# First context and keys ahead of a first x that is loaded by rows and turned on TensorE, with the first q in two parts

### Which function is being tuned?

```python
q = einsum('bsd,hdk->bhsk', layernorm(x), Wq)
k = einsum('bsd,hdk->bhsk', ctx, Wk)
v = einsum('bsd,hdk->bhsk', ctx, Wv)
p = softmax(where(mask == 0, -inf, q @ k.T / sqrt(32)))
x = x + (p @ v as rows of 512) @ Wo.T
x = x + mole(relu(mole(layernorm(x), W1, ...)), W2, ...)
```

### What was edited?

The first x is loaded by rows only, four loads of 128 rows, and TensorE turns each (`turn_first`) into a PSUM bank, from which ScalarE and VectorE make the two parts. The first q comes in two halves of 256 rows (`H`); the second half stands in unit 0's list. The first keys are split once into `k_parts` and then copied to their eight places by ScalarE (4), VectorE (2) and GpSimd (2). The context is loaded and split in two halves, one of them on GpSimd. The third keys move from unit 0's list to unit 1's, ahead of M 2. The third key weights (`wk` 2) are split inside unit 0's lists, no longer ahead of the loop. One row statistic more (of `stats` 0, 1) is taken ahead of the loop.

```diff
-BEFORE = [("M", 0), ("K", 0), ("Q", 0, 0, WHOLE)]
+BEFORE = [("M", 0), ("K", 0), ("H", 0)]
 PLAN = {
-    0: [("M", 1), ("K", 1), ("K", 2)],
-    1: [("M", 2)],
+    0: [("H", 1), ("M", 1), ("K", 1)],
+    1: [("K", 2), ("M", 2)],
 PREPARE_HI = {
-    0: [("wq", 1), ("wk", 3)],
+    0: [("wk", 2), ("wq", 1), ("wk", 3)],
 PREPARE_LO = {
-    0: [("centre", 1), ("stats", 0, 1), ("wq", 1), ("stats", 0, 2)],
+    0: [("centre", 1), ("stats", 0, 2), ("wq", 1)],
 POWERS = {
-    0: [("stats", 0, 1), ("stats", 0, 2)],
+    0: [("stats", 0, 2)],
 POOL = {
-    0: [("key1",)],
+    0: [("wk", 2), ("key1",)],
-WARM = [6, 11, 0, 10]
+WARM = [6, 10, 4]
...
 # loads
-                sp.dma_start(ctx_raw[:, LO, :, :], ctx).then_inc(loaded["ctx"], 16)
+                sp.dma_start(ctx_raw[:, LO, 0:2, :], ctx[:, 0:2, :]).then_inc(loaded["ctx0"], 16)
+                sp.dma_start(ctx_raw[:, LO, 2:C, :], ctx[:, 2:C, :]).then_inc(loaded["ctx1"], 16)
                 sp.dma_start(wk_raw[:, 0, LO, :, :], Wk[:, 0, :, :]).then_inc(loaded["wk0"], 16)
-                for c in range(C):
-                    sp.dma_start(xT_raw[:, LO, c, :], xT[0, :, c, :]).then_inc(xT0_loaded[c], 16)
                 sp.dma_start(xrow0[:, 0, 0:D], x_rows[0, :, 0, :]).then_inc(x0_loaded[0], 16)
+                sp.dma_start(xrow0[:, 1, 0:D], x_rows[0, :, 1, :]).then_inc(x0_loaded[1], 16)
+                sp.dma_start(xrow0[:, 2, 0:D], x_rows[0, :, 2, :]).then_inc(x0_loaded[2], 16)
+                sp.dma_start(xrow0[:, 3, 0:D], x_rows[0, :, 3, :]).then_inc(x0_loaded[3], 16)
...
 # TensorE
+                def turn_first(s):
+
+                    pe.wait_ge(x0_loaded[s], 16)
+                    if s >= 2:
+                        pe.wait_ge(wlo["xT"], s - 1)
+                    for c in range(C):
+                        last = pe.transpose(p_bank[s % 2][:, c * P:(c + 1) * P], xrow0[:, s, c * P:(c + 1) * P],
+                                            ident[:, :])
+                    last.then_inc(x_turned, 1)
...
+                stage(("K", 0))
                 pe.wait_ge(constants, 2)
-                for n, a in enumerate(BEFORE[1:]):
-                    stage(a)
-                    if n < 2:
-                        warm(WARM[2 + n])
+                turn_first(0)
+                turn_first(1)
+                stage(("H", 0))
+                turn_first(2)
+                turn_first(3)
+                warm(WARM[2])
...
 # VectorE, ahead of the loop
-                prepare(("ctx",))
+                prepare(("wq", 0))
+                prepare(("ctx", 1))
                 prepare(("wk", 0))
-                prepare(("wq", 0))
-                for c in range(C):
-                    prepare(("xT", 0, c))
+                prepare(("turned", 0))
+                prepare(("turned", 1))
                 take(("K", 0))
+                place_first_keys()
+                take(("H", 0))
                 prepare(("stats", 0, 0))
-                take(("Q", 0, 0, WHOLE))
+                prepare(("turned", 2))
+                prepare(("turned", 3))
                 prepare(("mask", 0))
+                prepare(("stats", 0, 1))
...
 # GpSimd, ahead of the loop
+                first_context()
+                place_first_keys()
                 power(0, 0, 1)
                 prepare(("wk", 1))
-                prepare(("wk", 2))
+                power(0, 1, 2)
```

More of the change, by code:

```diff
@@ L104 @@
 }
-SPARE = [("M", 1), ("M", 2), ("V", 1)]
+SPARE = [("H", 0), ("M", 1), ("M", 2), ("V", 1)]
 MEANS = (slice(0, 1), slice(1, 2), slice(2, G))
@@ L391, in build @@
         loaded = {n: sem(f"{n}_loaded") for n in
-                  ["ctx", "wk0", "wk1", "wk2", "wk3", "wq0", "wq1", "wq2", "wq3", "wv", "wo", "xT1", "x1", "x1_again", "mask0", "mask1", "ar", "b",
+                  ["ctx0", "ctx1", "wk0", "wk1", "wk2", "wk3", "wq0", "wq1", "wq2", "wq3", "wv", "wo", "xT1", "x1", "x1_again", "mask0", "mask1", "ar", "b",
                    "w1_0", "w2_0"]}
@@ L410, in build @@
         c_summed = [sem(f"c_summed{i}") for i in range(4)]
-        xT0_loaded = [sem(f"xT0_loaded{c}") for c in range(C)]
+        x_turned = sem("x_turned")
         x0_loaded = [sem(f"x0_loaded{s}") for s in range(SUB)]
@@ L416, in build @@
         keys_pooled = sem("keys_pooled")
-        key0_hi, key0_lo = sem("key0_hi"), sem("key0_lo")
+        ctx0_lo, ctx1_lo = sem("ctx0_lo"), sem("ctx1_lo")
+        key0_by_act, key0_by_dve, key0_by_pool = sem("key0_by_act"), sem("key0_by_dve"), sem("key0_by_pool")
         zeros = sem("zeros")
@@ L421, in build @@
         wlo = {n: sem(f"{n}_lo") for n in ("wk", "wq", "wv", "wo", "xT", "lora", "wf", "ctx")}
-        full = {n: sem(f"{n}_full") for n in ("M", "K", "Q", "V", "PV", "Y", "X")}
-        hi = {n: sem(f"{n}_result_hi") for n in ("K", "Q", "V", "PV", "X")}
-        lo = {n: sem(f"{n}_result_lo") for n in ("M", "K", "Q", "V", "PV", "X")}
+        full = {n: sem(f"{n}_full") for n in ("M", "K", "Q", "H", "V", "PV", "Y", "X")}
+        hi = {n: sem(f"{n}_result_hi") for n in ("K", "Q", "H", "V", "PV", "X")}
+        lo = {n: sem(f"{n}_result_lo") for n in ("M", "K", "Q", "H", "V", "PV", "X")}
         y1_copied, y1_added = sem("y1_copied"), sem("y1_added")
@@ L442, in build @@
         ATT_VARS = TILES * SUB
-        freed = {"M": lo["M"], "K": lo["K"], "Q": lo["Q"], "V": lo["V"], "Y": y1_added, "X": lo["X"], "Z": zs_copied}
+        freed = {"M": lo["M"], "K": lo["K"], "Q": lo["Q"], "H": lo["H"], "V": lo["V"], "Y": y1_added, "X": lo["X"], "Z": zs_copied}
         LORA = 4
@@ L519, in _ @@
                         sp.dma_start(b_raw[:, :], Bb).then_inc(loaded["b"], 16)
-                sp.wait_ge(full["Q"], G)
+                sp.wait_ge(full["Q"], G - 1)
                 sp.dma_start(xT_raw[:, LO, :, :], xT[1]).then_inc(loaded["xT1"], 16)
@@ L528, in _ @@
                 sp.dma_start(x1_in[:, :, :], x_rows[1]).then_inc(loaded["x1"], 16)
-                sp.wait_ge(full["Q"], 2 * G)
+                sp.wait_ge(full["Q"], 2 * G - 1)
                 sp.dma_start(w1_0_raw[:, :, LO, :], Wf[:, 0:2, 0, :]).then_inc(loaded["w1_0"], 16)
@@ L576, in score @@
                         if u == 0:
-                            pe.wait_ge(*((lo["K"], 1) if p else (key0_lo, 1)))
-                        if s == 0:
+                            pe.wait_ge(key0_by_act, 2 * p + 2)
+                            pe.wait_ge(key0_by_pool if p else key0_by_dve, 2)
+                        if u < SUB:
+                            if s % 2 == 0:
+                                pe.wait_ge(lo["H"], s + 1 + p)
+                        elif s == 0:
                             pe.wait_ge(lo["Q"], 2 * number(("Q", t, g)) - 1 + p)
@@ L618, in ready @@
                     if a[0] == "K":
-                        pe.wait_ge(wlo["ctx"], 1)
+                        pe.wait_ge(ctx0_lo, 1)
+                        pe.wait_ge(ctx1_lo, 1)
                         pe.wait_ge(wlo["wk"], a[1] + 1)
@@ L637, in stage @@
                         z1(0)
+                        return
+                    if a[0] == "H":
+                        half_of_q(a)
                         return
@@ L680, in free, with half_of_q @@
                         pe.wait_ge(signal, MEANS[before[1]].stop if before[0] == "M" else
-                                   number(before) * (2 if before[0] == "Q" else 1))
+                                   number(before) * (2 if before[0] in ("Q", "H") else 1))
+                def turn_first(s):
[6 more added lines that the diff above has]
+                    last.then_inc(x_turned, 1)
+                def half_of_q(a):
+                    free(a)
+                    pe.wait_ge(wlo["wq"], 1)
+                    pe.wait_ge(wlo["xT"], 2 * a[1] + 2)
+                    cols = slice(a[1] * 2 * P, (a[1] + 1) * 2 * P)
+                    for c in range(C):
+                        for n, (i, j) in enumerate(PARTS):
+                            last = pe.matmul(bank_of(a)[:, 0:2 * P], wq[:, 0, i, c, :], xnT[:, j, c, cols],
+                                             start=(c == 0 and n == 0), stop=(c == C - 1 and n == len(PARTS) - 1))
+                    last.then_inc(full["H"], 1)
                 def turn_x(t, s, place, a=None):
@@ L1058, in prepare @@
                     elif what == "xT":
-                        act.wait_ge(xT0_loaded[a[2]] if a[1] == 0 else loaded["xT1"], 16)
+                        act.wait_ge(loaded["xT1"], 16)
                         copy(xnT[:, HI, a[2], :], xT_raw[:, LO, a[2], :]).then_inc(whi["xT"], 1)
@@ L1070, in prepare @@
                     elif what == "ctx":
-                        act.wait_ge(loaded["ctx"], 16)
-                        copy(ctxT[:, HI, :, :], ctx_raw[:, LO, :, :]).then_inc(whi["ctx"], 1)
+                        own = slice(2 * a[1], 2 * a[1] + 2)
+                        act.wait_ge(loaded[f"ctx{a[1]}"], 16)
+                        copy(ctxT[:, HI, own, :], ctx_raw[:, LO, own, :]).then_inc(whi["ctx"], 1)
```

(63 more changed lines are left out.)

4 lines of the change are left out of this document (2 added, 2 removed).

### Where does the old version spend its time?

One profiled execution on the slowest core, in us unless ns is written; L12 is line 12 of the kernel. 1 busy time (PEld: TensorE's weight loads), 2 busy tenths in 40 slices (PEclk: granted clock), 3 DMA queues, 4 the chain that ended last, 5 costly groups with the idle time before them and its releaser, 6 DMA issues.

```text
span 350.3 us, 6058 instructions; the slowest of 8 cores (348.8 to 350.3 us)
## 1 busy us (share of the span) xinstructions
PE 337.3 (96%) x1945; PEld 292.5 (83%) x1945; DVE 263.4 (75%) x713; ACT 182.3 (52%) x509; POOL 143.7 (41%) x196
## 2 busy tenths in 40 slices
PE   7788999999999999999999999999999999999996
PEld 7677887878888777879779899899998998989884
DVE  4699699998979995469788568386684865856746
ACT  2769899999987898247634223221421333221120
POOL 9148968777764666056231700510603206200000
PEclk9999999999999999999999999999999999999999
DMA  7982707300003003205002000304003021020006
GB/s 130 288 283 54 190 4 254 110 0 0 3 1 122 4 8 114 60 3 179 11 0 60 2 0 14 111 2 124 0 2 123 2 83 43 0 67 0 2 0 240
DMA packets 14703, 23.56 MB, mean 67 GB/s; under 512 B 3568, under 2 KB 5872, under 8 KB 14192
## 3 DMA queue, kind: packets, MB, share of 16 engines
q1 hardware_dynamic: 14672, 23.17, 22.3%
HBM read 20.28 MB, written 2.10 MB: 64 GB/s over the span
## 4 chain that ended last, share of the span: by engine, by line
PE 70%; DVE 11%; ACT 7%; DMA 6%; issue 3%; POOL 2%; SPq 1%; DVEq 0%; POOLq 0%; ACTq 0%
PE banks L919 23%; PE banks L743 21%; PE banks L670 12%; PE banks L914 3%; DVE probs L1531 3%; ACT probs L1150 3%; DMA xT_raw<-xT 3%; DMA b_raw<-Bb 3%; PE banks L770 2%; PE banks L583 2%; PE banks L593 2%; PE banks L714 1%; DVE xnT L1361 1%; DVE xrow L1709 1%; DVE pT L1361 1%
## 5 line engine op out<-in xcount | busy, mean ns | idle before, releaser
L919 PEld LDWEIGHTS banks<-w2s,hid 128*128 128x128 f32 x576 | 76.6, 189 | 2.7
L919 PE MATMUL banks<-w2s,hid 128*128 128x270 f32 x576 | 77.9, 289 | 0.0
L1251 ACT ACTIVATE hid<-hid_raw 128x512 fp32r<-128x512 f32 x32 | 20.2, 632 | 88.8 <-DVE hid_raw L1591 88.8
L1975 POOL TENSOR_TENSOR w_raw<-w_raw 128x256 f32<-128x256 f32 x28 | 24.8, 885 | 100.6 <-DMA w_raw<-Wf 89.6
L1709 DVE TENSOR_TENSOR xrow<-banks,xrow 128x540 f32<-128x540 f32 (+1 forms) x64 | 45.0, 711 | 18.4 <-PE banks L919 17.9
L1150 ACT ACTIVATE probs<-probs,neg_top 128x154 f32<-128x154 f32 x128 | 52.5, 417 | 3.8 <-DVE neg_top L1531 3.7
L743 PE MATMUL banks<-xops,w1s 128*128 128x512 f32 x210 | 53.1, 393 | 0.0
L743 PEld LDWEIGHTS banks<-xops,w1s 128*128 128x128 f32 x210 | 38.3, 188 | 7.4 <-DVE hid_raw L1591 0.3
L1531 DVE CUSTOM_DVE_ANT_0 probs<-banks,bias,rstd 128x154 f32<-128x154 f32 x128 | 40.7, 375 | 3.5 <-ACT probs L1150 1.5
L1929 POOL TENSOR_TENSOR normed<-probs,inv_total 128x512 f32<-128x512 f32 x32 | 33.5, 1048 | 21.2 <-DVE inv_total L1540 20.9
L583 PE MATMUL banks<-keys,qT 128*128 128x308 f32 x128 | 27.3, 322 | 3.5 <-DVE qT L1361 1.4
(11 more groups left out here) (163 smaller groups left out, 617.3 us busy)
## 6 DMA issues: line engine op xcount, KB each, us to landing
w_raw<-Wf SPq DMA_DIRECT2D x16, 512.0 KB, 4.9
out<-xrow SPq DMA_DIRECT2D x8, 256.0 KB, 2.2
wq_raw<-Wq SPq DMA_DIRECT2D x4, 256.0 KB, 9.3
wk_raw<-Wk SPq DMA_DIRECT2D x4, 256.0 KB, 9.6
xT_raw<-xT SPq DMA_DIRECT2D x4, 256.0 KB, 10.3
xrow<-x SPq DMA_DIRECT2D x4, 256.0 KB, 9.5
wv_raw<-Wv SPq DMA_DIRECT2D x1, 1024.0 KB, 12.9
xT_raw<-xT SPq DMA_DIRECT2D x1, 1024.0 KB, 6.6
```

The lines of the kernel that those rows point to most:

```text
L919: done = pe.matmul(y_place(p, t, s)[:, half, 0:DZ // 2], rows, w2(p, i, b)[:, cols], start=(i == 0 and m == 0), stop=(i == 1 and m == 2))
L1975: nc.gpsimd.tensor_tensor(own[:, to, :], own[:, one, :], own[:, two_, :], op).then_inc(w1_sums, 1)
```

### How long did it take before?

| | before |
|---|---|
| time, median of three | 352.4 us |
| profiled execution: time, span of the slowest core | 352.07 us, 350.3 us |
| busy share of the span: PE, DVE, ACT, POOL | 96%, 75%, 52%, 41% |
| first scores on TensorE start | 20.02 us |
| scores of unit 1 on TensorE start | 24.86 us |
| one key product (12 matmuls of 256 columns) | 1.67 us |
| granted TensorE clock from 0 to 80 us | 1.00 |

### Faster or slower?

The kernel now needs 7.8% more time.

The kernel after took 379.57 us (median of six executions, 378.83 to 380.68), the kernel before 352.51 us beside it: a ratio of 1.0783, 95% interval 1.076 to 1.0806. Measured a second time later, unchanged, it took 365.61 us against 352.99, a ratio of 1.0367 (1.0348 to 1.0386); whether on the same chip is not on record.

What follows compares the result with a forecast made beforehand. TensorE, VectorE and ScalarE follow fixed lists, so one late product holds what follows, with TensorE busy 96% of the span. 5.9 us late less 2 us given back: 352.4 + 3.9 = 356.3 us, range 353.4 to 358.6.

Steps and rivals of the forecast that it cites:

- The hole: TensorE in unit 1: third keys wait for GpSimd's low part of their weights, ending near 30.2; some 4.5 us idle.
- What comes behind it: Behind the late third keys, the centring of wq goes from 27.81 to near 33.7, 5.9 us late, holding VectorE.
- What is given back: Slack of TensorE (busy 8.99) and VectorE (8.20) in the 10 us from 30 to 40 returns 2 of 5.9 us.
- The start: Up to the first scores: about even; first read at 21.5 to 22.5 us instead of 21.41, second near 26.

### Why was the prediction wrong?

The way was right, slower, and so was the wait that I named; the size was far off. I forecast 3.9 us, 5.9 us for a late product less 2 us given back. The first measurement was 27 us slower, the repeat 12.6. Three steps failed in the 12.6 us: the start, which I put at nothing, cost 3.8 us; the wait in unit 1 cost 9.05 us instead of 5.9, because TensorE's clock was halved behind it; and nothing of it was given back. The other 14 us went with a lower clock for which I had no term.

The main cause of the kernel's own loss is that the third keys stand in unit 1 ahead of the means of wq, while what they need comes late: their weights, and a moment earlier their PSUM bank. Everything behind them in TensorE's list waits with them. The place in unit 1 and the late weights, put together into the kernel before with nothing else of the change, took it from 352.59 to 360.98 us. In the kernel after, the means ahead of the third keys and the weights split early took the ratio to the kernel before from 1.0367 to 1.0163, 7.2 us; the order alone gave 1.0282 and the weights alone 1.0306.

- **The hole.** I said that GpSimd would end the low part of the third key weights near 30.2 us and that TensorE would idle for some 4.5 us. In the first profile it ended at 32.17 on a core that read early, and TensorE idled 4.35 us; in the repeat TensorE idled 5.58 us on the slowest core. The wait is the one I described, somewhat longer.
- **What comes behind it, a step that failed.** I had the centring of wq 5.9 us late, near 33.7. It came at 37.33 on that early core, 9.5 us late, and two terms were missing. The start had already put the reads 2 us back there. And the clock fell to 0.50, which is 1.2 GHz, after TensorE had stood idle, so that the third keys and the means took 2.50 and 2.68 us instead of 1.67 and 1.89 (2.90 and 3.43 in the repeat). With the wait filled by useless matmuls they took 1.67 and 1.89 again, and the kernel 364.25 instead of 365.61 us. The Trainium skill, page "TensorE: Matmul & The Clock Gate", Part 1, says that the gate's resting state is half the clock and that activity releases it; the trace agrees, 0.50 behind the hole and 1.00 from 38 us on.
- **What is given back, a step that failed.** I took 2 us back because VectorE was busy only 8.20 and TensorE 8.99 of the 10 us from 30 to 40. None came back. The same row has ScalarE at 9.31 and GpSimd at 9.79 us, which I left out: the stretch had two engines that were nearly full. In the repeat the 10 us from 43 to 53, behind the read that was 12.85 us late, have nearly the same busy times (TensorE 9.24, VectorE 8.52, ScalarE 9.69, GpSimd 9.78 us): the slack moved with the chain. The table sets the first read of unit 2 beside the span, on the slowest core and as means of eight cores:

| kernel | read, slowest core | its span | read, mean | span, mean | difference of the means |
|---|---|---|---|---|---|
| before | 30.03 | 350.3 | 28.91 | 349.46 | 320.6 |
| before, third keys in unit 1 and their weights late | 38.44 | 359.1 | 37.39 | 357.75 | 320.4 |
| after, repeated | 42.88 | 363.7 | 41.08 | 362.12 | 321.0 |
| after, hole filled to fit | 41.35 | 362.1 | 39.05 | 360.38 | 321.3 |
| after, weights early | 39.31 | 360.8 | 38.36 | 359.31 | 321.0 |
| after, means first and weights early | 34.35 | 356.1 | 33.38 | 354.81 | 321.4 |
| the same, x turned ahead of the keys | 31.78 | 354.5 | 31.59 | 353.05 | 321.5 |
| after, means first alone | 37.18 | 360.8 | 36.48 | 359.23 | 322.8 |

 So a delay at that read goes to the end whole, within 1 us. In the last row the clock was at 0.57 from 36 to 40 us, behind that read, and more was lost there.
- **The start, a step that failed.** I counted the first read at 21.5 to 22.5 and the second near 26. They came at 25.75 and 29.89 in the repeat, and in the mean of eight cores at 24.57 and 28.77, where the kernel before had 20.17 and 24.97. In the first profile TensorE turned the first x at 13.15 us on core 0, behind the first keys, which waited for a part of the context that GpSimd subtracts behind its memsets (10.08 to 11.56 us), although the rows had landed by 10.7. Turning x ahead of the keys, in the kernel with means first and weights early, brought the first read 2.6 us forward and the time from 358.12 to 356.73 us. The halved clock had a part in the start too: on five of eight cores of the repeat the first transposes took 1.48 to 1.91 us instead of 1.03, and these cores read their first scores at 24.72 to 25.75 us, the other three at 23.43 to 24.07.
- **A second wait that I didn't see.** With the weights early, the third keys waited 3.22 us for their PSUM bank, and the kernel still took 363.51 us. The list had to be read for weights and for banks.
- **The 14 us beyond.** In the first six executions pairs of cores ran at a granted clock near 0.90 in the mean; in the profiled one this was 0.81 from about 42 to 202 us. I had no term for it. No step of the profile before shows it, and the repeat didn't either. What sets it off stays open. It was in six of six executions of the first measurement, in one of four with the means first, and in none of 28 executions of the seven other variants, four of them with an idle hole of 6.64 us. The Trainium skill, page "TensorE: Matmul & The Clock Gate", Part 1, tells of a peak-current limiter that takes a whole die to 13/16 of the clock once three of its cores run dense matmuls, and holds it while the load lasts. The level agrees with 0.81; the rest doesn't: in the profiled execution cores 6 and 7 fell while cores 4 and 5 of their die stayed at 1.00, it ended near 202 us with TensorE busy 5.00 of the 5 us that follow 200, and the kernel before, which keeps TensorE busy 96% of the span, had 0.988 or more on every core in 21 executions.

Of the 12.6 us, 7.2 go with the two edits on the third keys and 1.4 with the order of x and the first keys. Some 4 us are left, at a ratio of 1.0126, and no run takes them away. The means of the eight cores say where they stand: 1.75 us are there at the first read, 0.9 more come by the read of unit 2, and 0.9 behind it.

### What carries over to other kernels?

Where each engine follows a fixed list, ask of every product that moves down the list what it waits for at the new place, the operands and the bank as well, and what stands behind it. Slack that an engine shows behind the place of a wait is not a reserve: look at the busiest engine of that stretch, and see whether the slack is itself a wait for the chain that will be late. Compare all cores and not one, as here their first reads spread by more than 2 us. And measure the changed kernel a second time before a part of its time is put down to the change.

### What did the runs show of the hardware?

- A granted clock of 0.81 on a pair of neighbouring cores for 160 us (42 to 202 us), beginning and ending in the same place on both (cores 6 and 7: 0.82 and 0.81 from 42 to 44 us, 0.90 and 0.91 from 200 to 205), with TensorE busy 149.5 of the 150 us from 50 to 200. It cost about 15 us: 336.1 us from the read of unit 2 to the end on these two cores, 320.3 to 322.1 on the other six.
- The clock fell behind the idle hole of unit 1 (core 0: idle 4.35 us, granted 0.50 from 34 to 36 us), and did not when the same hole was filled with matmuls whose result nobody reads (1.00 from 32 to 40 us). Filling it took 1.4 us off the kernel's time.
- With a hole of 3.21 to 3.25 us on every core, the clock fell on six cores and not on two; the two read the scores of unit 2 at 36.34 and 37.22 us, the six at 38.59 to 39.31.
- An fp32 matmul of 128 columns is two records and takes 0.23 us at full clock (34 records in 3.96 us for 17).
